# Query products of a head pair on 64 rows and two banks, with the key maxima and exponentials moved

### Which function is being tuned?

```python
def softmax_kernel(data, proj, is_query, eps=0.0001):
    data_dash = einsum('bhnd,md->bhnm', data * normalizer, proj)
    diag = sum(data ** 2, axis=-1, keepdims=True) * 0.5 * normalizer ** 2
    if is_query:
        m = max(data_dash, axis=-1, keepdims=True)
    else:
        m = max(data_dash, axis=(-2, -1), keepdims=True)
    return ratio * (exp(data_dash - diag - m) + eps)

for i in range(DEPTH):                      # DEPTH = 2
    ...
    qp = softmax_kernel(q, proj[i], True)
    kp = softmax_kernel(k, proj[i], False)
    k_sum = kp.sum(axis=2)
    d_inv = 1.0 / einsum('bhnm,bhm->bhn', qp, k_sum)
    ctx = einsum('bhnm,bhnd->bhmd', kp, v)
    o = einsum('bhmd,bhnm,bhn->bhnd', ctx, qp, d_inv)
    ...
```

### Which lines change?

Query products: the block-diagonal `proj` becomes a plain one of 64 + 64 rows. For two token tiles, one bank takes head 0 of both and the next bank head 1 of both, in products of 64 rows by 256 columns; the maxima, biases and exponentials follow that layout. Key products of the next pair now run ahead of the transposes in a fixed order (`TURNS`); the key maximum is turned (`kt`) ahead of the outputs and spread (`kb`) after the first output job, and the key exponentials stand ahead of the query exponentials of their pair for all pairs but the first. The additions of `bo` to `X` go two to a pair instead of eight in the second. `keep_busy` issues products that nobody reads: two ahead of each `kt`, and two ahead of the first `ctx`.

```diff
--- before.py
+++ after.py
@@ -67,6 +67,8 @@
 SLOTS = 3
 BANKS = 8
 COLS = 32
+TURNS = [("key", 0), ("key", 1), ("exp", 0), ("key", 2), ("exp", 1), ("key", 3), ("exp", 2), ("key", 4), ("exp", 3), ("key", 5), ("exp", 4),
+         ("key", 6), ("key", 7), ("exp", 5), ("exp", 6), ("exp", 7)]
 
 
 def visit_tiles(v):
@@ -121,16 +123,17 @@
             else:
                 stages.append(("qd" + s, 8, "A"))
             stages.append(("ctx" + s, 1, "D"))
-            for t in range(NT):
-                stages.append(("eT" + s, 1, "A" if t % 2 else "D"))
-                if more:
+            for what, t in TURNS:
+                if what == "exp":
+                    stages.append(("eT" + s, 1, "A" if t % 2 else "D"))
+                elif more:
                     stages.append(("kd" + ahead, 1, "AD"))
-            stages.append(("o" + s, 2, "D"))
             if more:
                 stages.append(("kt" + ahead, 1, "D"))
-            stages.append(("o" + s, 2, "D"))
+            stages.append(("o" + s, 1, "D"))
             if more:
                 stages.append(("kb" + ahead, 1, "D"))
+            stages.append(("o" + s, 3, "D"))
         stages += [(f"wo{l}", 6, "D"), (f"y2_T{l}", 4, "AD"), (f"wo{l}", 2, "D"),
                    (f"up{l}.0", 2, "A"), (f"y2_T{l}", 4, "AD"), (f"up{l}.0", 6, "A"), (f"down{l}.0", 8, "D")]
         for fb in range(1, MLP):
@@ -340,7 +343,7 @@
         d_rows = place("d_rows", [P, N], F32, at_e)
         v_sum = place("v_sum", [P, D], F32, at_e + 4096)
         proj_nat = place("proj_nat", [P, 2, 2, DH])
-        proj = place("proj", [P, 2, NBF])
+        proj = place("proj", [P, NBF])
         rowv = place("rowv", [P, 3, D])
         colv = place("colv", [P, DEPTH, 40])
         stats = place("stats", [P, 4, 6])
@@ -844,7 +847,7 @@
                 def max_turn(hp):
 
                     n = JOB[f"kt{l}.{hp}"]
-                    open_job(n)
+                    keep_busy(n, 2)
                     pe.wait_ge(kmax_ready, 4 * l + hp + 1)
                     pe.transpose(bank(n)[0:2, 0:P], kmaxp[:, :], ident[:, :]).then_inc(job_full, 1)
 
@@ -862,17 +865,24 @@
                 for hp in range(HEADS // 2):
                     s = f"{l}.{hp}"
                     more = hp + 1 < HEADS // 2
-                    for t in range(NT):
-                        n = JOB_AT["qd" + s, t]
-                        open_job(n)
-                        pe.matmul(bank(n), q_T[:, hp, t * P:(t + 1) * P], proj[:, :, :].rearrange("p a m -> p (a m)"),
-                                  start=True, stop=True).then_inc(job_full, 1)
-                        if hp == 0 and t == 1:
+                    for t in range(0, NT, 2):
+                        n = [JOB_AT["qd" + s, t + h] for h in range(2)]
+                        for h in range(2):
+                            open_job(n[h])
+                        for i in range(2):
+                            for h in range(2):
+                                mm = pe.matmul(bank(n[h])[:, i * NBF:(i + 1) * NBF], q_T[h * DH:(h + 1) * DH, hp, (t + i) * P:(t + i + 1) * P],
+                                               proj[h * DH:(h + 1) * DH, :], start=True, stop=True)
+                                if i:
+                                    mm.then_inc(job_full, 1)
+                        if hp == 0 and t == 0:
                             max_turn(0)
-                        if hp == 0 and t == 3:
+                        if hp == 0 and t == 2:
                             max_spread(0)
                     n = JOB["ctx" + s]
                     open_job(n)
+                    if hp == 0:
+                        keep_busy(n, 2)
                     for h in range(2):
                         pe.wait_ge(kexp_done, 2 * (4 * l + hp) + h + 1)
                         for mh in range(2):
@@ -881,15 +891,18 @@
                                                kd[:, h, t, mh * P:(mh + 1) * P], V[:, t, 2 * hp + h, :],
                                                start=(t == 0), stop=(t == NT - 1))
                     mm.then_inc(job_full, 1)
-                    for t in range(NT):
-                        n = JOB_AT["eT" + s, t]
-                        evacuated("qd" + s, t + 1)
-                        open_job(n)
-                        for q in range(4):
-                            mm = pe.transpose(bank(n)[:, q * P:(q + 1) * P], G[:, t, q * P:(q + 1) * P], ident[:, :])
-                        mm.then_inc(job_full, 1)
-                        if more:
+                    for what, t in TURNS:
+                        if what == "exp":
+                            n = JOB_AT["eT" + s, t]
+                            evacuated("qd" + s, t // 2 * 2 + 2)
+                            open_job(n)
+                            for q in range(4):
+                                mm = pe.transpose(bank(n)[:, q * P:(q + 1) * P], G[:, t, q * P:(q + 1) * P], ident[:, :])
+                            mm.then_inc(job_full, 1)
+                        elif more:
                             key_job(hp + 1, t)
+                    if more:
+                        max_turn(hp + 1)
                     evacuated("ctx" + s, 1)
                     for c in range(2):
                         evacuated("eT" + s, 4 * c + 3)
@@ -902,10 +915,8 @@
                                     mm = pe.matmul(bank(n)[h * DH:(h + 1) * DH, :], ctx_sb[:, part, 2 * h + mh, :],
                                                    E_T[:, 2 * h + mh, c * HALF:(c + 1) * HALF], start=(mh == 0), stop=(mh == 1))
                             mm.then_inc(job_full, 1)
-                        if more and c == 0:
-                            max_turn(hp + 1)
-                        if more and c == 1:
-                            max_spread(hp + 1)
+                            if more and c == 0 and i == 0:
+                                max_spread(hp + 1)
                 w_wait(f"wo{l}")
                 for t in range(NT):
                     if t % 4 == 0:
@@ -1333,8 +1344,7 @@
 
                 n = JOB[f"proj{l}"]
                 act.wait_ge(job_full, n + 1)
-                act.activation(proj[0:DH, 0, :], bank(n)[0:DH, 0:NBF], ACT.Copy, scale=NORMALIZER)
-                act.activation(proj[DH:P, 1, :], bank(n)[DH:P, 0:NBF], ACT.Copy, scale=NORMALIZER)
+                act.activation(proj[:, :], bank(n)[:, 0:NBF], ACT.Copy, scale=NORMALIZER)
                 act.activation(proj_k[:, 0, :], bank(n)[:, 0:NBF], ACT.Copy, scale=NORMALIZER).then_inc(job_act, 1)
 
             ln_gb = lambda l, first: (colv[:, l, first:first + 4], colv[:, l, first + 4:first + 8])
@@ -1428,32 +1438,35 @@
 
                     n = JOB_AT[f"qd{l}.{hp}", t]
                     act.wait_ge(qbias_ready, NT * (4 * l + hp) + t + 1)
-                    for h in range(2):
-                        ins = act.activation(G[:, t, h * NBF:(h + 1) * NBF], bank(n)[:, h * NBF:(h + 1) * NBF], ACT.Exp, bias=nqmax[:, t, h:h + 1])
+                    h = t % 2
+                    for i in range(2):
+                        at = t - h + i
+                        ins = act.activation(G[:, at, h * NBF:(h + 1) * NBF], bank(n)[:, i * NBF:(i + 1) * NBF], ACT.Exp, bias=nqmax[:, at, h:h + 1])
                     ins.then_inc(job_act, 1)
 
                 for t in range(NT):
                     key_out(0, t)
                 for hp in range(HEADS // 2):
                     s = f"{l}.{hp}"
-                    if hp:
-                        o_to_hi(hp - 1)
-                    for t in range(2):
-                        query_exp(hp, t)
+                    if hp == 0:
+                        for t in range(2):
+                            query_exp(hp, t)
                     act.wait_ge(job_done, DONES[JOB["kb" + s]])
                     for h in range(2):
                         act.activation(kd[:, h, :, :], kd[:, h, :, :], ACT.Exp, bias=nkmax[:, h:h + 1]).then_inc(kexp_done, 1)
-                    for t in range(2, NT):
+                    if hp:
+                        o_to_hi(hp - 1)
+                    for t in range(0 if hp else 2, NT):
                         query_exp(hp, t)
                     if hp == HEADS // 2 - 1:
                         split_hi(f"up{l}.0")
-                    for t in range(NT):
-                        if t % 2:
+                    for what, t in TURNS:
+                        if what == "exp" and t % 2:
                             n = JOB_AT["eT" + s, t]
                             act.wait_ge(job_full, n + 1)
                             act.activation(E_T[:, :, t * P:(t + 1) * P], bank(n).rearrange("p (q n) -> p q n", q=4), ACT.Identity,
                                            bias=eps_ones[:, 0:1]).then_inc(job_act, 1)
-                        if hp + 1 < HEADS // 2:
+                        if what == "key" and hp + 1 < HEADS // 2:
                             key_out(hp + 1, t)
                 o_to_hi(HEADS // 2 - 1)
                 split_hi(f"down{l}.0")
@@ -1880,9 +1893,10 @@
```

(36 more changed lines are left out.)

### Where does the old version spend its time?

The page is one execution under the profiler, slowest core; times in us unless marked ns, Lnnn a source line. Parts: engine busy times, 40 slices in busy tenths (PEclk is TensorE's granted clock), DMA queues, the critical chain, the costliest instruction groups (busy, mean ns, idle before and its releaser), DMA issues.

```text
span 1770.9 us, 20816 instructions
## 1 busy us (share of the span) xinstructions
PE 1704.5 (96%) x8257; PEld 1360.1 (77%) x8257; DVE 1078.2 (61%) x1657; ACT 725.3 (41%) x966; POOL 979.0 (55%) x528
## 2 busy tenths in 40 slices
PE   7999999999899999999999999999999999999997
PEld 6877678888777668888878787877878778888873
DVE  7789877999877978443275433343332576433376
ACT  4636554332554654332412656555564221211112
POOL 3448322567778887776504767667676452333312
PEclk9999999999999999999999999999999999999998
DMA  8952121554332222432416877777774602121001
GB/s 294 252 142 25 1 75 36 132 122 98 80 53 25 1 1 49 96 48 48 152 57 231 295 252 257 258 249 267 252 258 168 199 7 67 54 71 54 18 1 48
DMA packets 147664, 212.11 MB, mean 120 GB/s; under 512 B 43724, under 2 KB 60336, under 8 KB 147472
## 3 DMA queue, kind: packets, MB, share of 16 engines
q1 hardware_dynamic: 98464, 176.96, 30.6%
q0 software_dynamic: 43984, 18.84, 8.7%
q10 hardware_dynamic: 5120, 14.99, 2.5%
HBM read 186.69 MB, written 30.08 MB: 122 GB/s over the span
## 4 chain that ended last, share of the span: by engine, by line
PE 70%; DVE 11%; POOL 8%; DMA 4%; issue 4%; ACT 3%; SPq 0%; DVEq 0%; ACTq 0%; POOLq 0%
PE PS L681 21%; PE PS L683 20%; PE PS L682 20%; POOL table_w L2510 3%; POOL table_c L2510 3%; PE PS L880 2%; DMA table_w<-edge_add,edge_ix 2%; PE PS L724 1%; DVE rden L1924 1%; POOL slots_x L2548 1%; POOL W L2428 1%; DVE h_op L2150 1%; PE PS L889 1%; DMA table_c<-edge_add,edge_ix 1%; ACT W L1536 1%
## 5 line engine op out<-in xcount | busy, mean ns | idle before, releaser
L2428 POOL TENSOR_TENSOR W<-raw,W 128x2048 fp32r<-128x2048 f32 x34 | 162.4, 4778 | 259.7 <-ACT W L1282 259.7
L2510 POOL DMA_INDIRECT table_w<-edge_add,edge_ix x128 | 208.9, 1632 | 98.6 <-DMA table_w<-edge_add,edge_ix 57.2
L2510 POOL DMA_INDIRECT table_c<-edge_add,edge_ix x128 | 210.7, 1646 | 73.4 <-DMA table_c<-edge_add,edge_ix 35.2
L681 PE MATMUL PS<-op_b,W 128*128 128x512 f32 x576 | 226.0, 392 | 1.3 <-issue 0.9
L682 PE MATMUL PS<-op_b,W 128*128 128x512 f32 x576 | 224.5, 390 | 0.0
L683 PE MATMUL PS<-op_b,W 128*128 128x512 f32 x576 | 224.5, 390 | 0.0
L681 PE MATMUL PS<-W,op_a 128*128 128x512 f32 x480 | 188.9, 394 | 6.1 <-POOL W L2428 2.9
L683 PE MATMUL PS<-W,op_a 128*128 128x512 f32 x480 | 187.9, 391 | 0.0
L682 PE MATMUL PS<-W,op_a 128*128 128x512 f32 x480 | 187.9, 391 | 0.0
L2553 POOL TENSOR_TENSOR W<-raw,W 128x2048 fp32r<-128x2048 f32 x30 | 143.4, 4792 | 44.4 <-ACT W L1536 44.4
L1282 ACT ACTIVATE W<-raw 128x2048 fp32r<-128x2048 f32 x40 | 77.0, 1927 | 156.1 <-PE PS L683 121.0
(11 more groups left out here) (438 smaller groups left out, 3911.1 us busy)
## 6 DMA issues: line engine op xcount, KB each, us to landing
raw<-in_L_ffn_w_dram SPq DMA_DIRECT2D x46, 1024.0 KB, 5.6
raw_e<-in_L_ffn_w_dram SPq DMA_DIRECT2D x22, 1024.0 KB, 5.8
raw_v<-in_L_ffn_w_dram SPq DMA_DIRECT2D x22, 1024.0 KB, 5.1
raw<-in_L_mix_W_dram SPq DMA_DIRECT2D x16, 1024.0 KB, 5.5
raw<-table_c SPq DMA_DIRECT2D x10, 1024.0 KB, 5.2
key_row<-key_dram SPq DMA_DIRECT2D x32, 256.0 KB, 4.1
w_row<-in_edge_weight_dram SPq DMA_DIRECT2D x32, 256.0 KB, 5.1
table_w<-zero POOLq DMA_DIRECT2D x4, 1024.0 KB, 12.4
```

The lines of the kernel that those rows point to most:

```text
L681: pe.matmul(ps, lhs_hi, rhs_hi, start=start, stop=False)
L2428: pool.tensor_tensor(lo_at, raw[:, r % 2, :], hi_at.bitcast(F32), ALU.subtract).then_inc(lo_done, 1)
L2510: pool.indirect_dma_start(out=tb, out_offset=bass.IndirectOffsetOnAxis(ap=edge_ix[:, i, c:c + 1].bitcast(U32), axis=0), in_=edge_add[:, i, ...
```

### How fast was the old version?

| what | value |
|---|---|
| median of 3 runs | 1771.79 us (1770.99 to 1774.31) |
| profiled execution | 1772.62 us, span 1770.9 us |
| TensorE busy | 1704.5 us, 96% of the span |
| VectorE, ScalarE, GpSimd busy | 61%, 41%, 55% |
| query product records (L868), three pairs of layer 1 | 48, mean 599 ns, two for one product |
| output product records (L902), the same stretch | 96, mean 599 ns, 64 columns of weights each |
| query maxima (L1883) and key maxima (L1853) on VectorE | 683 and 689 ns each |
| query exponentials (L1432), key exponentials (L1445) on ScalarE | 503 and 1997 ns each |
| reciprocals (L1924) on VectorE | 3349 ns each |
| longest wait of TensorE for a key exponential | 0.4 us |

### Faster or slower?

Change in run time: -0.85%.

The changed kernel takes 1758.39 us (median of 4 runs, 1756.47 to 1762.27) against 1773.05 us for the kernel before in the same rounds: ratio 0.9915, 95% interval 0.9891 to 0.9938, or 14.7 us less. The profiled execution took 1756.47 us with a span of 1754.7 us. In the round of the run with the gap filled, one of its ten executions and two of the thirteen of the kernel before took 2301 to 7224 us; without these three the two medians there are 1771.3 and 1772.3 us.

A forecast was written before the change was run, and what follows sets the result against it. Bound taken as a loop through TensorE, VectorE and ScalarE, 29.8 us per head pair. Exponentials save 1.9 + 0.8, delayed outputs cost 1.9, net 0.8 us; 6 x 0.8 = 5 us, giving 1767 us, range 1758 to 1776.

The forecast's parts named there:

- Two 64-row halves overlap: Query products on TensorE: eight per pair cost about 7.1 us and were expected to take about 3.6 us.
- The forecast for the case that they did not: Halves don't overlap: query products stay near 7 us, outputs add about 2 us per transition, 1784 us; slower overall 0.18.
- The key exponential and half of the first query exponentials leave the loop: Between second reciprocal and context products: first key exponential, 1.9 us, and 0.8 of 1.64 us of query exponentials go.
- the outputs wait for the key maximum: Ahead of the outputs: 1.4 us of delay with one E_T job moved behind; first reciprocal 1.6 us later.
- the spread of the maximum: Key spread inside the outputs, ahead of the second denominator: 0.8 us of idle, second reciprocal 1.9 us later.
- VectorE's work, about 27 us per pair, doesn't shrink: VectorE's work in each head pair stays about 27 us, swallowing most of TensorE's 3.5 us.
- The first pair of a layer gains nothing: First pair of each layer: key maxima still gate the context products, so no gain.
- The scatters on GpSimd are not what TensorE waits for: GpSimd scatters sharing the attention stretch don't hold up TensorE, so the gain should reach the end.
- The unread products fill waits: First pair of a layer: the products that nobody reads only occupy waits; no separate size given.
- the transitions: Three transitions between head pairs in each of two layers: 0.8 us gained at each, 5 us in all.

The follow-up runs named there:

- the run with the gap filled: Kernel before with 64-row query products on two banks, plus five unread products ahead of a pair's context (two in the first pair): 1771.75 us against 1774.49, ratio 0.9984.

### Why the prediction had the direction right and the size wrong

The main cause of the 14.7 us is that two legs of nearly equal length met ahead of the context products of each head pair, and the change shortened both. One was TensorE's own work. The other ran through the two reciprocals on VectorE and the query and key exponentials on ScalarE. With the order of work changed alone the kernel took 1774.14 us against 1773.76, and with the query products changed alone and TensorE kept busy it took 1771.75 us against 1774.49, both without a measurable difference; together they gave 1758.39 us against 1773.05. In the profiled executions a pair went from 29.7 to 27.7 us, six times: 12.2 us of 16.2. Most of the rest, 3.9 us, is a second cause that has nothing to do with the pairs, told in the sixth point.

Point by point:

- *Two 64-row halves overlap, so the query products fall from 7.1 to about 3.6 us.* They do: 7.13 us became 3.99, which is 3.1 us instead of 3.5 for TensorE. The Trainium skill, "TensorE: Matmul & The Clock Gate", Part 3: Packing small matmuls — row/col tiling, says that matmuls on different row groups of the array run at the same time; the trace agrees, with 32 records of 376 ns each within 3.99 us. The forecast for the case that they did not, 1784 us, fell with it.
- *The key exponential and half of the first query exponentials leave the loop, 1.9 + 0.8 = 2.7 us.* Right. From the end of the second product with a reciprocal (608.45 + 0.69 before, 188.65 + 0.69 after) to the context it was 613.70 - 609.14 = 4.56 us before and 191.06 - 189.34 = 1.72 us after, 2.8 us less.
- *Against that, the outputs wait for the key maximum, so the first reciprocal begins 1.6 us later in the pair, and with the spread of the maximum (the small product that hands it to all partitions) between the outputs the second begins 1.9 us later.* This is the term that was mis-sized, and the step that failed. Counted from the start of the context products, the first reciprocal began after 600.49 - 583.93 = 16.6 us before and 181.13 - 163.35 = 17.8 us after, 1.2 us later. The second began after 605.00 - 583.93 = 21.1 us before and 185.20 - 163.35 = 21.9 us after: 0.8 us later, not 1.9. The spread brought no further delay. The 0.8 us that it was feared for was idle of the weight loader, which the matmuls ahead of it cover: TensorE went from the spread to the next output job in 0.3 us (181.02 to 181.33). And the turned maximum's two small VectorE operations, 0.5 us, no longer stand between the two reciprocals, so these moved 0.4 us closer. A transition thus gained 2.8 - 0.8 = 2.0 us, as measured, not 0.8.
- *VectorE's work, about 27 us per pair, doesn't shrink and swallows most of what TensorE saves.* Half right. VectorE was busy for 29.0 and 24.3 us in two pairs of the kernel before, 26.6 us on average, and 25.4 us in a pair of 27.7 us after. That sum set nothing; what counts is where it works without a stop, from the first reciprocal to the first query maximum, and that leg is the one of the point before. Of TensorE's 3.1 us, about 1.0 went into the unread products and the wait ahead of the turned maximum: TensorE was busy for 29.4 us of a pair before and 27.3 after.
- *The first pair of a layer gains nothing.* Nearly: the first context began 0.4 us earlier in layer 0, and 0.1 us earlier in layer 1 beyond what layer 0 had gained. It waits for the key exponentials there as forecast.
- *The scatters on GpSimd are not what TensorE waits for.* No run shows TensorE waiting for them, but GpSimd's operation on a weight of the MLP was left out. In the profiled kernel before it lay over VectorE's first low part (the rounding rest) of the last outputs, which took 3.05 us instead of 0.69; TensorE waited 2.9 us for that part and then had a stretch at half clock. In the profiled changed kernel GpSimd's operation came after that part, and 3.9 us went away with it. The kernel before with that operation moved 7.5 us later, and nothing else, took 1769.51 us against 1773.15. This is a matter of where two independent streams happen to meet, not of the change as such, and so luck in part. Its share in the medians isn't fixed: in the changed kernel with the operation 3.7 and 7.5 us earlier (1762.48 and 1757.70 us) it began 0.2 and 4.6 us after that part had ended in the profiled executions, so only its removal from the kernel before is shown.
- *The unread products fill waits.* They do more. Without them the changed kernel took 1761.14 us, and in the profiled execution the context products behind two short waits in the first pair of layer 1 ran at half clock, 13.9 us instead of 7.4.

So 4.8 us of gain were forecast and 14.7 measured. Of the 9.9 us between them, the transitions are 7.4 (12.2 against 6 x 0.8 = 4.8); the other 2.5 us are no more than the collision at the output projection cost, 3.6 us in the medians and 3.9 in the traces.

### What carries over to other kernels?

When an engine's wait at the meeting point is only 0.4 us, the busy engine and the chain of waits are equally long, and a change that shortens one of them is worth at most that wait; work out both legs, and price a change as about the smaller of the two savings (here 2.0 us on the leg through VectorE and ScalarE, 2.1 us on TensorE's). An idle time in the row of the weight loader is not idle time of TensorE until the matmul row shows it too. On a kernel that runs TensorE at full clock, look at the gaps that a faster stage opens before the stage itself: here 3.1 us saved per pair cost 50 us over the kernel until unread products filled the gap.

### What did the runs show of the hardware that was not expected?

With only the query products made shorter, a gap of 3.2 us opened ahead of the context products of six of the eight pairs and was followed by half clock in each: TensorE's granted clock went from the 2.4 GHz level to the 1.2 GHz level (0.50), the 64 context products took 12.9 to 13.9 us instead of 7.33, and 50 us were lost over the kernel. With the gap filled by unread products the clock stayed at 1.00 there. Shorter waits were enough in some places: of 1.49 and 0.69 us with some matmuls between them in one of two layers, and of 1.50, 0.70 and 1.42 us in another kernel, while 1.5 and 0.8 us were not in its other layer. The Trainium skill, "TensorE: Matmul & The Clock Gate", Part 1: The HAM clock gate, says that the throttled state is the default and that activity releases it; the runs agree in that the clock fell behind idle gaps and not where they were filled.

An operation of GpSimd on 128x2048 elements, 5.2 us long, holds up VectorE operations with two SBUF operands that would run beside it. A 128x512 subtraction that else takes 0.69 us took 5.61, 3.05 or 1.25 us, as it began early or late under it, and ended 0.6 us after GpSimd's operation each time; a 128x2 addition took 5.67 instead of 0.16. So VectorE doesn't run slower, it stands until GpSimd is done. With GpSimd's operation at 647.36 to 652.58, a reciprocal and a product with an operand in PSUM kept their times under it (3.35 us from 647.05, 0.69 us from 650.51). The Trainium skill, "GPSIMD Engine Reference", section 1. Specifications, says that GpSimd's SBUF interfaces are shared with VectorE and that there is contention with VectorE instructions that have two SBUF inputs; the traces agree. The profile names GpSimd's weight as the releaser of TensorE's wait of 2.9 us, though VectorE's part ended 0.6 us after it and TensorE began 0.1 us after that; with the weight operation moved behind, TensorE started 14.2 us before GpSimd did, so the wait was for VectorE.
